# Summing four of the sixteen mixed weight blocks on the vector engine, late in the program

## What was changed

`N_SUM = 4` of the 16 units are summed by DVE: a unit is 8 steps (one per adapter), the first a multiplication by the adapter's weight, the rest multiply-and-add into a float32 accumulator kept in `xn[0]`, the last writing `w_m`. The units are renumbered so that the four are the upper output halves (`oc = 1`) of input blocks 4 to 7, and the host lays their 1 MB out by adapter. The first kind runs all 32 steps on DVE after its loop over chunks; the second kind runs 8 of them in the 8 slots of its last chunk, one per slot, and 24 in the last stage, two behind each of its first 12 tiles. PE waits for all four (`v_wm`) before the first tile of the last stage that reads an output block of 4 or more. The second kind's last stage goes by output block, so that this is its tile 12.

```diff
+def second_rest():
+    return [("f", m, ob) for ob in range(NB) for m in range(3)
+            if m < 2 or ob < NB - N_END]
...
-             [2, 4, 6, 7, 7], list(range(12, 38, 2)) + [44, 52, 60], [32, 36],
+             [2, 4, 6, 7, 7], list(range(12, 36, 2)), [32, 36],
...
-              [13, 17, 21, 25, 29, 33, 37, 40, 43, 46, 49, 51, 54, 57, 60, 62],
+              [13, 17, 21, 25, 29, 33, 37, 40, 43, 46, 49, 51],
...
-              [], [("f", m, ob) for m in range(3) for ob in range(NB)][:-N_END])
+              [], second_rest())
...
-        e.wait_ge(a_wm, N_MIX)
+        e.wait_ge(a_wm, N_PM)
...
+        summed = next(gi for gi, (kind, m, ob) in enumerate(half.rest) if ob >= NB // 2)
         for gi, (kind, m, ob) in enumerate(half.rest):
+            if gi == summed:
+                e.wait_ge(v_wm, N_SUM)
...
+    def sum_step(e, half, step):
+        i, k = divmod(step, N_ADP)
+        u = N_PM + i
+        db, oc = MIXED[u]
+        acc = xn[0][:].bitcast(F32)
+        part = wst[u % 2][:, k * CH:(k + 1) * CH]
+        weight = s_cst[:, C_SELW + k:C_SELW + k + 1]
+        if k == 0:
+            e.wait_ge(q_mix[u % 2], 16 * (u // 2 + 1))
...
+            e.tensor_scalar(out=acc, in0=part, scalar1=weight, scalar2=None,
+                            op0=ALU.mult).then_inc(v_sum, 1)
+        elif k < N_ADP - 1:
+            e.wait_ge(v_sum, (N_ADP - 1) * i + k)
+            e.scalar_tensor_tensor(out=acc, in0=part, scalar=weight, in1=acc,
+                                   op0=ALU.mult, op1=ALU.add).then_inc(v_sum, 1)
+        else:
+            e.wait_ge(v_sum, (N_ADP - 1) * i + k)
+            e.scalar_tensor_tensor(out=w_m[:, db * D + oc * CH: db * D + (oc + 1) * CH],
+                                   in0=part, scalar=weight, in1=acc,
+                                   op0=ALU.mult, op1=ALU.add).then_inc(v_wm, 1)
...
+                if half is SECOND and c == half.n_chunk - 1:
+                    sum_step(e, half, eb)
...
+        if half is FIRST:
+            for step in range(N_SUM * N_ADP):
+                sum_step(e, half, step)
...
             e.tensor_tensor(out=out_sb[gi % 4], in0=out_sb[gi % 4],
                             in1=xt_sb[half.xt_at(gi)], op=ALU.add).then_inc(v_y, 1)
+            if half is SECOND and gi < N_ADP * (N_SUM - 1) // 2:
+                sum_step(e, half, N_ADP + 2 * gi)
+                sum_step(e, half, N_ADP + 2 * gi + 1)
```

More of the change, by code:

```diff
@@ L27 @@
 N_MIX = 16
+N_SUM = 4
+N_PM = N_MIX - N_SUM
+N_ADP = 8
+MIXED = ([(db, 0) for db in range(NB)] + [(db, 1) for db in range(NB)])
 N_ROWS = 9
@@ L252, in build_program @@
     v_outr = sem("v_outr")
+    v_sum = sem("v_sum")
+    v_wm = sem("v_wm")
     v_sg = sem("v_sg")
@@ L412, in tensor_program @@
                 si += 1
+    def sum_step(e, half, step):
[7 more added lines that the diff above has]
+            e.wait_ge(q_mix[u % 2], 16 * (u // 2 + 1))
+            if i == 0:
+                e.wait_ge(q_tr[0], 16 * half.transfers_before(half.tiles(), 0))
+            else:
+                e.wait_ge(v_wm, i)
+            e.tensor_scalar(out=acc, in0=part, scalar1=weight, scalar2=None,
[4 more added lines that the diff above has]
+                                   op0=ALU.mult, op1=ALU.add).then_inc(v_sum, 1)
+        else:
+            e.wait_ge(v_sum, (N_ADP - 1) * i + k)
+            e.scalar_tensor_tensor(out=w_m[:, db * D + oc * CH: db * D + (oc + 1) * CH],
+                                   in0=part, scalar=weight, in1=acc,
+                                   op0=ALU.mult, op1=ALU.add).then_inc(v_wm, 1)
     def vector_program(e, half):
@@ L630, in keep_mixed @@
     def keep_mixed(e, u):
-        db, oc = divmod(u, 2)
+        db, oc = MIXED[u]
         e.wait_ge(t_mix, u + 1)
@@ L721, in load_mix @@
             if u >= 2:
-                e.wait_ge(t_mix, u - 1)
+                if u - 2 < N_PM:
+                    e.wait_ge(t_mix, u - 1)
+                else:
+                    e.wait_ge(v_wm, u - 1 - N_PM)
                 e.wait_ge(q_mix[u % 2], 16 * (u // 2))
@@ L739, in gpsimd_program @@
                 load_mix(half.mix_at[n] + 2)
+        for u in range(N_PM + 2, N_MIX):
+            load_mix(u)
     def newest():
@@ L810 @@
     wsel = np.asarray(L0_ffn_W, np.float32)[ids]
-    wsel = np.ascontiguousarray(
-        wsel.reshape(2, 4, 2, CH, NB, 4, 32).transpose(4, 2, 1, 6, 0, 5, 3)
-        .reshape(N_MIX, P, 8 * CH))
+    by_rows = (wsel.reshape(2, 4, 2, CH, NB, 4, 32).transpose(4, 2, 1, 6, 0, 5, 3)
+               .reshape(NB, 2, P, 8 * CH))
+    by_adapter = (wsel.reshape(N_ADP, 2, CH, NB, P).transpose(3, 1, 4, 0, 2)
+                  .reshape(NB, 2, P, N_ADP * CH))
+    wsel = np.ascontiguousarray(np.stack([(by_rows if u < N_PM else by_adapter)[at]
+                                          for u, at in enumerate(MIXED)]))
     weights = np.asarray(L0_ffn_weights, np.float32)
```

## The program it belongs to

```python
xn = _layernorm(x)                                   # x: 4 x 4096 x 1024
k = xn @ Wk.T ; v = xn @ Wv.T ; r = sigmoid(xn @ Wr.T)
kv = k * v                                           # scanned over the 4096 positions:
#   wkv = state + exp(time_first) * kv ; state = decay * state + kv
s = (r * wkv) @ Wo.T
W_m = sum_k weights[k] * W[ids[k]]                   # 8 of 32 adapters, 1024 x 1024 each
g = silu(xn @ W_m.T + b_m)
out = x + s * g
```

## Baseline

| what | us |
| --- | --- |
| time, median of 3 runs (lowest to highest) | 391.21 (391.07 to 392.26) |
| the profiled execution: its time / span of its slowest core, core 1 | 391.0 / 389.4 |
| spans of odd cores 1, 3, 5, 7 | 389.4, 387.7, 386.0, 387.9 |
| spans of even cores 0, 2, 4, 6 | 386.7, 387.2, 387.7, 385.9 |
| core 1: PE busy / DVE busy | 372.9 (96%) / 254.5 (65%) |
| core 1, 305 to 346 us (41 us of the last stage): PE / DVE busy | 41.00 / 16.92 |
| one product of 8 matmuls in the chain of waits | 1.73 |
| SCALAR_TENSOR_TENSOR on DVE, 128x512 float32, mean of 24 | 0.743 |

### Profiler output for the unedited kernel

How to read it: one execution, slowest core, us unless ns; L and a number is a source line. 1 busy time by engine, 2 the same in 40 slices (tenths; PEclk the granted TensorE clock), 3 DMA queues, 4 the chain that set the end, 5 groups by cost and what they waited for, 6 DMA issues and landing times.

```text
span 389.4 us, 6376 instructions; the slowest of 8 cores (385.9 to 389.4 us)
## 1 busy us (share of the span) xinstructions
PE 372.9 (96%) x1918; PEld 171.9 (44%) x1918; DVE 254.5 (65%) x428; ACT 131.8 (34%) x180; POOL 66.4 (17%) x131
## 2 busy tenths in 40 slices
PE   2699899999999999999999999999999999999996
PEld 0374344444444444444444444444444444444443
DVE  2457788778778778777877887667666633444334
ACT  1432554543443443444235333332222322211221
POOL 1542324123223222222122121101000000000000
PEclk9989999999999999999999999999999999999999
DMA  4999999959879859979658507893900155455522
GB/s 120 234 170 224 218 230 255 236 122 189 151 171 203 178 108 215 190 133 196 124 106 161 114 1 136 168 244 103 197 21 0 55 145 157 148 146 163 149 95 85
DMA packets 32150, 59.01 MB, mean 152 GB/s; under 512 B 17904, under 2 KB 18160, under 8 KB 29808
## 3 DMA queue, kind: packets, MB, share of 16 engines
q0 software_dynamic: 4320, 25.17, 36.5%
q1 hardware_dynamic: 11664, 29.37, 23.6%
q10 hardware_dynamic: 16128, 4.03, 7.6%
HBM read 73.50 MB, written 6.29 MB: 205 GB/s over the span
## 4 chain that ended last, share of the span: by engine, by line
PE 86%; DMA 8%; DVE 2%; POOL 1%; issue 1%; ACT 1%; DVEq 0%; POOLq 0%; ACTq 0%; SPq 0%
PE pv L292 35%; PE pk L292 25%; PE pk L390 11%; PE pr L292 11%; DMA w_kvr<-w 4%; DMA xbuf<-x 3%; PE pm L305 2%; DMA outr<-x 2%; PE pt L286 1%; DVE s_st L420 1%; ACT xn L563 1%; POOL s_rstd L694 1%; POOL s_nmr L697 0%; DVE y_sb L545 0%; POOL s_vep L691 0%
## 5 line engine op out<-in xcount | busy, mean ns | idle before, releaser
L292 PE MATMUL pk<-xnt,w_kvr 128*128 128x512 bf16 (+1 forms) x528 | 121.9, 374 | 4.2 <-DMA w_kvr<-w 4.1
L292 PE MATMUL pv<-xnt,w_kvr 128*128 128x512 bf16 (+1 forms) x528 | 122.2, 375 | 0.0
L484 DVE TENSOR_TENSOR_SCAN y_sb<-s_dec,carry,kv_sb 128x512 f32<-128x512 f32 x64 | 82.2, 1285 | 5.1
L292 PEld LDWEIGHTS pk<-xnt,w_kvr 128*128 128x128 bf16 x528 | 49.9, 98 | 64.9 <-issue 12.5
L292 PEld LDWEIGHTS pv<-xnt,w_kvr 128*128 128x128 bf16 x528 | 52.0, 99 | 58.9
L477 DVE TENSOR_TENSOR kv_sb<-k_sb,pv 128x512 f32<-128x512 f32 x64 | 44.0, 687 | 41.2 <-PE pv L292 39.6
L594 ACT COPY k_sb<-pk 128x512 f32<-128x512 f32 x64 | 37.4, 585 | 76.9 <-PE pk L292 76.8
L390 PE MATMUL pk<-xnt,w_m 128*128 128x512 bf16 x192 | 45.4, 379 | 0.0
L292 PE MATMUL pr<-xnt,w_kvr 128*128 128x512 bf16 x192 | 45.4, 379 | 0.0
L292 PE MATMUL pv<-outr,w_o 128*128 128x512 bf16 (+1 forms) x192 | 44.5, 375 | 0.0
L626 ACT ACTIVATE k_sb<-pk,s_bias 128x512 f32<-128x512 f32 x24 | 16.5, 688 | 62.4 <-PE pk L390 62.4
(11 more groups left out here) (55 smaller groups left out, 187.5 us busy)
## 6 DMA issues: line engine op xcount, KB each, us to landing
wst<-wsel POOLq DMA_DIRECT2D x16, 1024.0 KB, 9.6
outr<-x SPq DMA_DIRECT2D x20, 512.0 KB, 7.6
w_kvr<-w POOLq DMA_DIRECT2D x12, 512.0 KB, 20.8
xbuf<-x SPq DMA_DIRECT2D x12, 512.0 KB, 8.9
xbuf<-xt SPq DMA_DIRECT2D x24, 256.0 KB, 3.5
yt<-kv_sb SPq DMA_DIRECT2D x12, 256.0 KB, 2.3
yt<-y_sb SPq DMA_DIRECT2D x11, 256.0 KB, 2.3
w_o<-wo POOLq DMA_DIRECT2D x2, 1024.0 KB, 13.6
```

The costliest lines, as they stand in the source:

```text
L292: mm = e.matmul(bank[:, lo:hi], weights[:, base + db * P: base + (db + 1) * P], moving[:, db * CH + lo: db * CH + hi], start=(db == 0), st ...
L484: e.tensor_tensor_scan(out=y_sb[n % 2][:, 1:1 + CH], data0=s_dec[:, eb:eb + 1].broadcast_to((P, CH)), data1=kv_sb[n % 2][:], initial=carry ...
```

## Forecast, written ahead of the run

PE work plus added waits bounds the time, with odd core 1 slowest: a 3.4 us stop less 2.6 us saved gives +0.8, plus 1.7 for the clock makes +2.5 us, 393.7 us, range 391.8 to 395.3.

## Timing with the edit

Run time went up by 0.56%.

| | before | with the change |
| --- | --- | --- |
| time, median of the runs side by side | 390.92 us (18 runs) | 394.68 us (18 runs) |
| ratio, 95% interval | | 1.0056 (1.0035 to 1.0077) |
| the same two kernels in a second set of runs | 390.75 us (31 runs) | 392.73 us (10 runs), 1.0045 (1.0016 to 1.0074) |
| slowest odd core, mean of the undisturbed executions (before: of the second set) | 389.1 us | 391.5 us; again 390.9 us |
| slowest even core, the same | 388.3 us | 389.8 us; again 387.7 us |

The change makes the kernel slower by about 0.5%. Its profiled execution has a time of 407.56 us, because PE of even core 2 stood 13.3 us at a transposing transfer of its third chunk.

The account below looks back on a forecast made before the run.

Parts of the forecast that it names:

- Four units off PE: On every core, PE drops four units' work at 0.65 us each, 2.6 us saved; only even cores should keep it.
- hide all 32 steps under their products: Even cores: 32 DVE steps take some 29 us under 41 us of products made ahead, so the 2.6 us gain stays.
- PE never stops: Both kinds of core, from about 30 us to the end: time is PE work plus any wait the change adds.
- keep pace in the last stage: Odd cores' last stage: DVE needs 3.2 us per tile including two sum steps, PE 3.45 us, so DVE keeps up.
- the rival by which much shorter steps leave a stop of 2 us: Odd cores: shorter DVE steps on bfloat16 input, stop about 2 us, no clock fall, 390.6 us; no separate chance given.
- The stop: Odd cores, PE before tile 12 of the last stage: waits 3.2 us, about 3.4 with handovers; net +0.8 us.
- The fall of the clock: Odd cores after the stop: clock more likely than not falls from 2.4 to 1.2 GHz, costing 1.7 us.
- a fall of 1.7 us or none: Odd cores' last stage: 393.7 us with the 1.7 us clock loss taken in, 392.0 us without the fall.
- Late loads of the last two units: Could lengthen the stop; a 1 MB load lands 9.6 us after issue and has about 14; no chance given.

## Review

### Why the prediction was right, and where it missed

It forecast 393.7 us, 2.5 us more than before, and the time rose by 0.56%, some 2.2 us. The main cause of the measured outcome is that on the odd cores PE stands still for 3.42 us before tile 12 of the last stage, since DVE does the last two of its 32 sum steps only behind its own work for tile 11, and that the tensor engine's clock often falls with such a stop (on six of eight odd cores). With the two steps moved ahead of the tile's own work, and nothing else changed, 0.13 us is left of the stop, and from their first mixing matmul to the end the odd cores are 2.4 us faster than before instead of 2.8 us slower. Point by point:

- Four units off PE were to bring 4 x 0.65 = 2.6 us on every core. With the sums on the even cores alone, the even cores became 2.6 us shorter (293.1 to 290.5 us from first mixing matmul to end); with the two steps ahead, the odd ones 2.3 to 2.5. Right.
- The even cores were to hide all 32 steps under their products. In the last part they did. But the forecast took the time for PE's work plus waits from about 30 us on, "PE never stops", and that is not so: between 40 and 60 us of the kernel before, PE of core 1 was busy for 17.4 of 20 us. So it left out that the even cores' spans also hold an opening, which came out longer in the kernels in which the odd cores sum as well: of the 2.6 us, the even cores' spans kept 1.2 us at the median in the second set of runs (387.6 to 386.45 us) and 0.2 us in the first (387.4), against 3.2 us where only they sum (384.4). With the two steps moved ahead, this holds the time at a ratio of 0.9995. It does not make the change's own time, which an odd core set in 18 of 21 undisturbed executions. It starts with a gap of 2.3 to 5.0 us on DVE before 18 us; the cause of that is not shown.
- DVE was to keep pace in the last stage at 3.2 us per tile of 3.45. It did, with 0.38 us to spare at most tiles; the multiply-and-add on bfloat16 input took 0.75 us, as the 0.74 taken for it from float32 input. So the rival by which much shorter steps leave a stop of 2 us did not come.
- The stop was to last 3.2 us and 3.4 with handovers; it lasted 3.42. Two small misses cancel here: DVE's own work took 3.08 us and the handovers ahead of it and behind it 0.34. Filling the stop with matmuls left the odd cores 1.0 to 1.1 us above before, where 3.4 - 2.6 gives 0.8. The rest is mainly the first product behind the stop, which takes 0.14 us more than others: 3.45 + 0.14 - 2.6 = 1.0.
- The fall of the clock was sized at 1.7 us from the one in the opening of the kernel before. On average over eight odd cores it was 1.7 us too, and that the two agree is luck, since it is not one number: two cores had no fall, three lost 1.5 to 1.9 us and three 2.7 to 3.0 us. The step that was wrong in form is "a fall of 1.7 us or none"; it ranges from 0 to 3, and as the slowest of four odd cores sets the time, the scatter goes into it. The undisturbed executions of the change lie between 391.4 and 395.4 us in the first set, those of before, in the set of 31, between 389.5 and 392.3 us.
- Late loads of the last two units were to lengthen the stop if they came: on core 5 none did, as DVE's idle time ahead of each unit's first step is 0.0 us.

The granted clock takes two values here, 1.0 and 0.5, that is 2.4 and 1.2 GHz, and the numbers between are windows that hold both. The Trainium skill ("TensorE: Matmul & The Clock Gate", section "What's actually happening") says that the gate passes either all pulses or half of them, by how busy the engine has lately been, and that its monitor runs on its own time, not reset by the kernel. The traces agree: the same 3.4 us stop cost between 0 and 3.0 us, and on the four odd cores whose stop was filled with useless matmuls the granted clock stayed at 1.00.

### What to carry to other kernels

When work is moved from the bound engine to one with idle time, the total that fits is the easy half; ask of the last piece which instructions stand before it on its new engine. If one of them waits for the bound engine, the bound engine's wait for that piece is a full stop of the length of everything between, and here it was longer than what the move had saved. Put the moved pieces where the helper waits anyway, ahead of its wait: here that left 0.13 us of a stop of 3.42.

A stop of PE in a dense stage is to be priced with the clock: here 3.4 us of standing still cost 1.7 us more on average, up to 3.0. And where two kinds of cores share a program, the time is that of the slower kind: a 2.6 us gain on one kind alone moved the time by a ratio of 1.0001.

### What the runs showed of the hardware that was not expected

The same stop has no fixed price: core 1 in the second profile of the change stood still for 3.43 us and kept a granted clock of 1.00, while core 5 in the first one, after 3.42 us, ran until about 349 us at 0.5.

The opening of the even cores is not a constant of their instructions. Their first mixing matmul came at 92.8 to 94.4 us before, at 93.9 to 95.2 with only the even cores summing, and at 95.3 to 98.1 with the stop filled, though the changes all lie far behind it. In the second profile of the change the mean clock of even cores is 0.991 to 1.000, and before it was 0.999 to 1.000; PE of core 6 stands still there for 3.35 us at 15.4 us and runs at 0.50 from 18 to 24 us. Ahead of it DVE had stood idle for 3.17 us with nothing in the profile to wait for. Such a gap of DVE, 2.3 to 5.0 us at 10 to 13 us, is on all 16 even cores of the four profiles in which the odd cores sum too, and on none of the 8 even cores of the kernel before and of the one with only the even cores summing. What causes it was not tried.
